# A recommendation tower on one core: rows fetched by SyncE and ScalarE, a pick two tiles wide, and sample couples of 59 columns

### What does this kernel compute?

```
# ids [2048, 27]; 27 tables of 1000 to 125000 rows x 128, float32
e = stack([tbl_f[ids[:, f]] for f in range(27)], axis=1)     # [2048, 27, 128]
inter = einsum('bfd,bgd->bfg', e, e)[:, triu_i, triu_j]      # 351 pairs, k=1
z = concatenate([e.reshape(2048, -1), inter, dense_ctx], 1)  # [2048, 3823]
h = maximum(z @ W_top1 + b_top1, 0)                          # [2048, 512]
h = maximum(h @ W_top2 + b_top2, 0)                          # [2048, 256]
y = h @ W_top3                                               # [2048, 1]
```

### Which lines change?

Feature 25 is fetched by SyncE in nine tiles in place of four, with the row numbers in SBUF (32 read at a time) and two rows behind each weight load in the start. ScalarE fetches feature 24 of tiles 8 and 15, two or three rows behind the copies of each group, and issues the loads of the context and of the pick's row numbers. The pick is made for two tiles at once (tiles 2 to 13): the second tile's columns go into the fourth quarter of the group's bank, and are copied apart for the next tile. Samples lie in couples of 59 columns in place of 64. There are five weight stages for four, the result has 16 columns for 128, and the scratch for GpSimd's DMA descriptors is 2048 for 4096.

```diff
-    STAGES = 4
+    COUPLE = SLOT + NF
+    EMB = P // 2 * COUPLE + SLOT - NF
+    STAGES = 5
+    PICK_TO = TILES - 2
-    FETCH_TILES = [5, 8, 11, 14]
-    LOADED = 16
+    FETCH_TILES = [3, 4, 6, 8, 9, 11, 13, 14, LAST]
+    LOADED = 32
+    FETCH_BLOCK = 2
+    FETCHED_ACT = NF - 3
+    FETCH_ACT_TILES = [8, LAST]
+    FETCH_ACT_FROM = [1, 9]
+    FETCH_ACT_STEPS = [2, 3]
...
-            pick = later("pick", [PICK_ROWS, PICK_CHUNKS, P], F32R)
+            pick = later("pick", [PICK_ROWS, PICK_CHUNKS, 2 * P], F32R)
-        emb = [sb(f"emb_{k}", [P, P, SLOT]) for k in range(2)]
+        emb = [sb(f"emb_{k}", [P, EMB]) for k in range(2)]
-        y = sb("y", [P, P])
+        y = sb("y", [P, TILES])
...
             for n in range(STAGES, len(STAGED)):
                 load_weight(n)
-            sp.wait_ge(w_low_done, len(STAGED))
-            for t in range(PICK_FROM, TILES):
-                load_ctx(t)
-                if t < LAST:
-                    load_pick_ids(t)
-                if (t - 2) // 3 < len(FETCH_TILES):
-                    fetch_rows((t - 2) // 3, (t - 2) % 3)
+                for _ in range(FETCH_BLOCK):
+                    rows = fetch_row(number, rows)
+                    number += 1
+            for number in range(number, len(FETCH_TILES) * P):
+                rows = fetch_row(number, rows)
...
+            def fetch_rows_act(t, g, rows):
+                ...
+                step = FETCH_ACT_STEPS[n]
+                b0 = ((t - FETCH_ACT_FROM[n]) * GROUPS + g) * step
+                for b in range(b0, min(b0 + step, P)):
+                    if b % LOADED == 0:
+                        rows = load_rows_act(n, b)
+                    act.dma_start(fetched_act[b:b + 1, :], tables[FETCHED_ACT][bass.ds(rows[b % LOADED], 1), :]).then_inc(
+                        rows_fetched_act, 16)
+            def copy_next(t):
+                if t > PICK_FROM:
+                    act.wait_ge(group_used, t * GROUPS)
+                nc.scalar.activation(next_high[:], next_bank_of(t), ACT.Copy).then_inc(next_high_done, 1)
+                act.wait_ge(round_done, t * ROUNDS)
+                nc.scalar.activation(emb_columns(t + 1, PICKED, 1), by_couple(next_bank_of(t).unsqueeze(1)), ACT.Copy).then_inc(next_copied, 1)
...
-                if g == GROUPS - 1 and picked_in(t):
-                    pick_rows(t, bank_of(t, g)[:, FEATS - 1, :])
+                if g == GROUPS - 1 and picks_start(t):
+                    pick_rows(t, p_group[ORDER.index((t, g)) % 2][:, FEATS - 1:FEATS + 1, :])
...
-                        b = h * 2 * ROWS_Q + 2 * (r * BLOCKS + j)
-                        x = emb[t % 2][:, b:b + 2, :]
+                        at = (h * ROWS_Q + r * BLOCKS + j) * COUPLE
+                        x = emb[t % 2][:, at:at + 2 * SLOT]
                         last = nc.tensor.matmul(
                             bank[h * 2 * SLOT:(h + 1) * 2 * SLOT, j * 2 * NF:(j + 1) * 2 * NF],
-                            x.rearrange("p b f -> p (b f)"), x[:, :, 0:NF], start=True, stop=True)
+                            x, x.rearrange("p (b f) -> p b f", f=SLOT)[:, :, 0:NF], start=True, stop=True)
...
-    nc = bacc.Bacc("TRN2", target_bir_lowering=False, num_devices=1, dynamic_dma_scratch_size=4096)
+    nc = bacc.Bacc("TRN2", target_bir_lowering=False, num_devices=1, dynamic_dma_scratch_size=2048)
```

More of the change, by code:

```diff
@@ L58, in dlrm_tower @@
     WRAP = DELTAS
-    WIDE = NF + WRAP
-    STAGES = 4
+    WIDE = NF + WRAP - 1
+    STAGES = 5
     SEQUENCE = [0, 1, 2, 3, 4, 5, 6, "pairs", 7, 8]
@@ L68, in dlrm_tower, with picks_start, picked_before, gathered_feats @@
     PICK_FROM = 2
+    PICK_TO = TILES - 2
     PICK_ROWS = tables[PICKED].shape[0] // PICK_CHUNKS
     assert PICK_ROWS * PICK_CHUNKS == tables[PICKED].shape[0] and PICK_ROWS <= P
-    picked_t = ids_rows.rearrange("(t b) -> t b", b=P)
+    picked_t = ids_rows.rearrange("(t b) -> t b", b=2 * P)
     FETCHED = NF - 2
-    FETCH_TILES = [5, 8, 11, 14]
-    FETCH_PARTS = [0, 48, 96, P]
+    FETCH_TILES = [3, 4, 6, 8, 9, 11, 13, 14, LAST]
     FETCH_ROWS = tables[FETCHED].shape[0]
-    LOADED = 16
-    def picked_in(t):
-        return PICK_FROM <= t < LAST
-    def gathers_in(t, g):
-        return FEATS - (g == GROUPS - 1) * (picked_in(t) + (t in FETCH_TILES))
+    LOADED = 32
[4 more added lines that the diff above has]
+    FETCH_ACT_STEPS = [2, 3]
+    def picked_in(t):
+        return PICK_FROM <= t < PICK_TO
+    def picks_start(t):
+        return picked_in(t) and t % 2 == 0
+    def picked_before(t):
+        return picked_in(t) and t % 2 == 1
+    def gathered_feats(t, g):
+        if g < GROUPS - 1:
+            return range(FEATS)
+        return [k for k in range(FEATS) if not (g * FEATS + k == PICKED and picked_in(t))
+                and not (g * FEATS + k == FETCHED and t in FETCH_TILES)
+                and not (g * FEATS + k == FETCHED_ACT and t in FETCH_ACT_TILES)]
     ids_t = ids.rearrange("(t p) f -> p t f", p=P)
@@ L111, in later @@
                 return late.enter_context(nc.sbuf_tensor(name, shape, dt))
-            pick = later("pick", [PICK_ROWS, PICK_CHUNKS, P], F32R)
-            pick_ids = [later(f"pick_ids_{k}", [PICK_ROWS, P], I32) for k in range(2)]
+            pick = later("pick", [PICK_ROWS, PICK_CHUNKS, 2 * P], F32R)
+            pick_ids = later("pick_ids", [PICK_ROWS, 2 * P], I32)
             hid2 = later("hid2", [P, HID2], F32)
+        with nc.sbuf_tensor("y_rows", [TILES, P], F32) as y_rows:
+            pass
         stage_room = sb("stage_room", [P, STAGES, HID1])
@@ L119, in dlrm_tower @@
         fetched = sb("fetched", [P, 2, D])
+        fetched_act = sb("fetched_act", [P, D])
+        next_high = sb("next_high", [P, P], F32R)
+        next_low = sb("next_low", [P, P], F32R)
         table_row_sb = sb("table_row_sb", [PICK_ROWS, PICK_CHUNKS], I32)
         idx = sb("idx", [P, TILES, NF], I32)
+        fetch_ids_sb = sb("fetch_ids_sb", [2 * TILES, P], I32)
         gathered = sb("gathered", [P, RING, FEATS, D])
-        emb = [sb(f"emb_{k}", [P, P, SLOT]) for k in range(2)]
+        emb = [sb(f"emb_{k}", [P, EMB]) for k in range(2)]
         emb_high = sb("emb_high", [P, SPLIT, FEATS, P], F32R)
@@ L156, in dlrm_tower @@
         ctx_loaded = [sem(f"ctx_loaded_{k}") for k in range(2)]
-        pick_ids_loaded = [sem(f"pick_ids_loaded_{k}") for k in range(2)]
+        pick_ids_loaded = sem("pick_ids_loaded")
+        next_high_done = sem("next_high_done")
+        next_copied = sem("next_copied")
+        next_low_done = sem("next_low_done")
+        fetch_ids_loaded = sem("fetch_ids_loaded")
         y_stored = sem("y_stored")
         pick_done = sem("pick_done")
+        rows_fetched_act = sem("rows_fetched_act")
         rows_fetched = [sem(f"rows_fetched_{k}") for k in range(2)]
@@ L209, in ring_slot, with emb_columns, by_couple, next_bank_of @@
             return (t * GROUPS + g) % RING
+        def emb_columns(t, f, n):
+            return bass.AP(emb[t % 2], f, [[EMB, P], [1, n], [COUPLE, P // 2], [SLOT, 2]])
+        def by_couple(bank):
+            return bank.rearrange("p f (k u) -> p f k u", u=2)
         def bank_of(t, n):
             return p_group[ORDER.index((t, n)) % 2][:, 0:FEATS, :]
+        def next_bank_of(t):
+            return p_group[ORDER.index((t, GROUPS - 1)) % 2][:, FEATS, :]
+        def feats_in(t, g):
+            return FEATS - 1 if g == GROUPS - 1 and picked_before(t) else FEATS
         def occupant_before(t, n):
@@ L226, in diagonals @@
         def diagonals(first, rows):
-            return bass.AP(products, ROWS_Q + first * (ROWS_Q + 1),
+            return bass.AP(products, first * (ROWS_Q + 1),
                            [[WIDE * ROWS_Q, P], [ROWS_Q + 1, rows], [ROWS_Q, DELTAS]])
@@ L259, in load_weight, with load_rows, fetch_row @@
                 sp.dma_start(dst, src).then_inc(w_loaded[slot], 16)
[L261 to L268, removed]
-                    sp.wait_ge(group_transposed, FETCH_TILES[n - 2] * GROUPS + GROUPS)
[L270 to L282, removed]
+            def load_rows(n, b):
+                at = FETCH_TILES[n]
+                _, rows = nc.values_load_multi_w_load_instructions(
+                    fetch_ids_sb[at:at + 1, b:b + LOADED], engines=[mybir.EngineType.SP], min_val=0, max_val=FETCH_ROWS - 1,
+                    skip_runtime_bounds_check_because="ids are row numbers of the table")
+                return rows
+            def fetch_row(number, rows):
+                n, b = number // P, number % P
+                if b == 0 and n >= 2:
+                    sp.wait_ge(group_transposed, FETCH_TILES[n - 2] * GROUPS + GROUPS)
+                if b % LOADED == 0:
+                    rows = load_rows(n, b)
+                sp.dma_start(fetched[b:b + 1, n % 2, :], tables[FETCHED][bass.ds(rows[b % LOADED], 1), :]).then_inc(
+                    rows_fetched[n % 2], 16)
+                return rows
```

(123 more changed lines are left out.)

1 line of the change is left out of this document (removed).

### What does the profiler show before the change?

The page is one execution under the profiler, slowest core; times in us unless marked ns, Lnnn a source line. Parts: engine busy times, 40 slices in busy tenths (PEclk is TensorE's granted clock), DMA queues, the critical chain, the costliest instruction groups (busy, mean ns, idle before and its releaser), DMA issues.

```text
span 696.2 us, 12647 instructions
## 1 busy us (share of the span) xinstructions
PE 581.9 (84%) x4420; PEld 462.6 (66%) x4420; DVE 241.1 (35%) x491; ACT 246.2 (35%) x488; POOL 407.4 (59%) x419
## 2 busy tenths in 40 slices
PE   0557888989989697998969899697998989989897
PEld 0446666757767575785857777586786767778685
DVE  3233252514324151242414324151242415134255
ACT  3345344225333332333324243232333334243342
POOL 6756675665656467475655756567375666757300
PEclk9958898989989898898989999799899999999998
DMA  7546221121111111111111211111111111111100
GB/s 193 172 128 181 71 71 40 47 51 39 49 43 48 39 44 51 32 51 44 48 43 36 51 40 48 42 44 51 32 48 43 48 43 50 47 39 47 31 1 2
DMA packets 27041, 38.80 MB, mean 56 GB/s; under 512 B 12455, under 2 KB 16504, under 8 KB 26978
## 3 DMA queue, kind: packets, MB, share of 16 engines
q0 software_dynamic: 13280, 27.22, 15.1%
q1 hardware_dynamic: 13698, 10.77, 5.3%
HBM read 37.96 MB, written 0.01 MB: 55 GB/s over the span
## 4 chain that ended last, share of the span: by engine, by line
PE 61%; issue 16%; another core or an unknown queue 11%; ACT 6%; DVE 3%; DMA 2%; POOL 1%; SPq 0%; DVEq 0%; ACTq 0%
PE p_hid L668 14%; PE p_hid L669 13%; PE p_hid L670 13%; PE p_prod L735 8%; PE p_group L638 7%; ACT emb L351 4%; PE p_hid_t L700 2%; PE p_group L626 2%; PE p_group L625 1%; ACT emb_high L344 1%; PE p_group L655 1%; DMA gathered<-tbl_dram,idx 1%; POOL gathered L320 1%; DVE emb_low L469 1%
## 5 line engine op out<-in xcount | busy, mean ns | idle before, releaser
L320 POOL DMA_INDIRECT gathered<-tbl_dram,idx x415 | 407.2, 981 | 249.4 <-issue 101.7
L668 PE MATMUL p_hid<-w_high,emb_high 128*128 128x512 f32 x432 | 193.4, 448 | 2.9 <-issue 2.6
L670 PE MATMUL p_hid<-w_high,emb_low 128*128 128x512 f32 x432 | 178.8, 414 | 3.6 <-issue 3.6
L669 PE MATMUL p_hid<-w_low,emb_high 128*128 128x512 f32 x432 | 178.4, 413 | 3.8 <-issue 3.4
L469 DVE TENSOR_TENSOR emb_low<-p_group,emb_high 128x384 fp32r<-128x384 f32 x144 | 79.1, 557 | 179.2 <-ACT emb L351 137.3
L344 ACT ACTIVATE emb_high<-p_group 128x384 fp32r<-128x384 f32 x144 | 71.2, 495 | 159.0 <-remote 86.9
L477 DVE COPY prod<-p_prod 32x216 f32<-32x216 f32 x124 | 47.4, 382 | 223.7 <-ACT prod L370 182.5
L351 ACT ACTIVATE emb<-p_group 128x384 f32<-128x384 f32 x144 | 124.3, 864 | 0.0
L638 PE MATMUL p_group<-identity,gathered 128*128 128x128 f32 x415 | 80.1, 301 | 40.4 <-issue 21.4
L735 PEld LDWEIGHTS p_prod<-emb 128*64 128x64 f32 x1984 | 75.1, 148 | 58.1 <-issue 52.8
L735 PE MATMUL p_prod<-emb 128*64 128x54 f32 x1984 | 86.7, 236 | 31.5 <-issue 30.4
(11 more groups left out here) (73 smaller groups left out, 384.4 us busy)
## 6 DMA issues: line engine op xcount, KB each, us to landing
fetched<-tbl_dram SPq DMA_DIRECT2D x512, 0.5 KB
w_stage<-w_dense_dram SPq DMA_DIRECT2D x27, 256.0 KB
gathered<-tbl_dram,idx POOLq DMA_INDIRECT x415
pick_ids<-ids_rows_dram SPq DMA_DIRECT2D x13, 62.5 KB
w_stage<-w_pairs_dram SPq DMA_DIRECT2D x3, 252.0 KB
w_stage<-w_dram SPq DMA_DIRECT2D x2, 256.0 KB
w_stage<-tbl_dram SPq DMA_DIRECT2D x2, 250.0 KB
ctx_sb<-ctx_rows_dram SPq DMA_DIRECT2D x16, 13.5 KB
```

The costliest lines, as they stand in the source:

```text
L320: pool.indirect_dma_start(gathered[:, slot, k, :], None, tables[f], bass.IndirectOffsetOnAxis(ap=idx[:, t, f:f + 1], axis=0),).then_inc(gr ...
L668: nc.tensor.matmul(dst, high, w_high, start=start, stop=False)
L669: nc.tensor.matmul(dst, high, w_low, start=False, stop=False)
L670: return nc.tensor.matmul(dst, low, w_high, start=False, stop=stop)
```

### How long did it take before?

| | |
|---|---|
| time, median of 3 | 708.17 us (707.75 to 710.82) |
| profiled execution | 697.94 us, span 696.2 us |
| TensorE matmul busy | 581.9 us (84%) |
| TensorE weight load busy | 462.6 us (66%) |
| VectorE, ScalarE busy | 241.1 us, 246.2 us (35% each) |
| GpSimd busy | 407.4 us (59%) |
| mean granted TensorE clock | 0.913 |

### What was expected?

TensorE was taken to bound the kernel from about 60 us on; 47.2 - 27.6 - 0.3 = 19.3 us off it, perhaps 1 or 2 us from the start, and 2 us allowed for late copies and clock, gave 689 us, range 681 to 701.

### Did it help?

Run time went up by 20.4%.

The changed kernel takes 850.38 us (843.03 to 854.83, ten runs) and the kernel before 706.83 us (ten runs): a ratio of 1.204, 95% interval 1.199 to 1.210. It is 144 us slower. The profiled executions differ by 155.4 us (span 851.6 against 696.2). In the last experiment a few executions of both kernels lay over 1.5% above the fastest and are left out of its times and ratios.

The account below looks back on a forecast made before the run.

Parts of the forecast that it names:

- SyncE's rows: SyncE's queue: 1152 row issues at about 0.25 us, some 290 us of a queue with 600, beside the path.
- The wide pick: TensorE's pick: 208 matmuls taking 47.2 us become 96 of 288 ns, 27.6 us; 19.3 us off after 0.3 for tile 14.
- The gain: TensorE bounds the kernel from about 60 us on, so the 19.3 us taken off it is what counts.
- ScalarE's rows: ScalarE, 35% busy, gets 256 row issues; 2 us allowed for late copies and a lower granted clock.
- the fifth stage: In the start, where ScalarE waits for weights, a fifth weight stage may give 1 or 2 us back.
- The strongest way to the other side: GpSimd's 73.1 us of remote waits double with halved descriptor room, making it the limit: about 712 us; slower 0.06.

Follow-up runs that it names:

- the last experiment: The changed kernel with no row fetched by SyncE or ScalarE, GpSimd making all 420 gathers; 694.5 us, 0.9991 of the kernel before.

### Why was the prediction wrong?

The forecast was 689 us (681 to 701), with a chance of 0.88 that the change is faster. The measured time is 850.4 us, a ratio of 1.204.

**SyncE's rows were priced at 0.25 us each, 290 us of a queue with 600, and called beside the path. This is the step that failed.** The main cause of the slowdown is that SyncE can't issue 1152 rows with numbers from registers in the time that TensorE takes: the trace after has 146.1 us of TensorE's waits for them, of 155.4 us that the profiled execution is longer. With four fetched tiles in place of nine and all else as changed, the kernel took 710.3 us; with eight, 783.3 us; with nine at row numbers fixed in the program, which leaves out the register path and fetches other rows of the table, 695.9 us. The kernel before took 699.9 us beside them. The price was near the median of the DMA instruction, 225 ns. The pace is the time from the first row to the last, less the waits, over their number: 0.70 us after, and 0.83 us in the trace before, where 512 rows ran from 105.1 to 576.5 us with 46.7 us of waits in between. Of the 0.83 us, 0.18 are loads of row numbers from DRAM, which the change makes cheaper. Even with none of them, that trace gives 1152 x 0.65 = 749 us from 13 us on, where the rows start after the change: a last row near 762 us and, with the 24 us that follow the last row after, an end near 786, not 689. The gaps between a queue's instructions count, and a median leaves them out.

In the trace after, a row with its number from a register takes 0.41 us without a pause, 0.07 more with the number loads, and pauses of 0.70 us at a time bring it to 0.70. Where TensorE and the other engines stood idle (724.8 to 761.0 us) the pauses are gone and the pace is 0.48; where they worked (520 to 560 us) it is 0.82. So the price also depended on the work beside it. What the pauses wait for stays open.

**The wide pick was to save 19.3 us of TensorE's matmuls (208 of 128 columns against 96 of 256, by their mean lengths); it gave 11.** 269 to 288 ns is the reported length of one matmul, and they overlap. The timelines (start, us) of the kernel before and of the changed one with four fetched tiles, at the same clock level (2.4 GHz), show what a matmul really takes from the next:

```profile
346.54 0.28 PE L625 MATMUL p_group<-pick,table_high 125*128 125x128 f32 x1
346.65 0.28 PE L626 MATMUL p_group<-pick,table_low 125*128 125x128 f32 x1
```

```profile
313.05 0.29 PE L722 MATMUL p_group<-pick,table_high 125*128 125x256 f32 x1
313.17 0.28 PE L723 MATMUL p_group<-pick,table_low 125*128 125x256 f32 x1
```

They start every 0.11 us with 128 columns and every 0.12 with 256. Sixteen take 1.74 us (345.47 to 347.21) and 1.93 us (312.56 to 314.49), so 13 x 1.74 - 6 x 1.93 = 11.0 us is saved. That the wide matmul costs hardly more was right, the amount was not. The Trainium skill (Perfetto Trace Analysis, Per-instruction lifecycle) says that the end of a TensorE instruction is estimated from its size and a delay of SBUF; these rows agree that length is not cost.

**The gain was said to reach the end. It did not.** With no row fetched by either queue, the kernel took 694.5 us against 695.1 us for the kernel before on that chip, ratio 0.9991 (0.996 to 1.002): TensorE was busy 11.1 us less and idle 10.4 us more. Its own pauses before the product matmuls were 65.0 us for 30.4, but those before its other instructions fell: from 101 to 660 us all of its own pauses went from 59.5 to 65.1 us. Its waits for VectorE's low part rose there from nothing to 10.7 us, and those for the pairs fell from 6.7 us to nothing. Fetching no rows does not bring any of this back, so it does not come from the other queues' row instructions. Whether the wide pick, its extra copies, the couples of 59 columns or the mere order of instructions causes it was not tried.

**ScalarE's rows were allowed 2 us, for late copies and clock together; they cost about 6.** With four tiles fetched by SyncE behind the weight loads, taking ScalarE's 256 row fetches away moved the kernel from 1.0144 (1.007 to 1.022) to 1.0055 (1.001 to 1.010) of the time before. The intervals just overlap, and the one run with nine tiles at fixed row numbers kept ScalarE's rows at 695.9 us, against 699.9 before, so the 6 us are no fixed price.

**The start was expected to gain 1 or 2 us by the fifth stage; it lost 6.** Two row fetches behind each weight load spaced the loads, and ScalarE waited 40.8 us for weights (8.1 before); the first pair matmul came at 107.5 us and not 101.1. With four fetched tiles and no row fetched between the loads the wait was 7.6 us and that matmul came at 102.6 us, so no gain of the fifth stage shows there either.

**The strongest way to the other side was the wrong one.** It was GpSimd, with half the room for its gather descriptors, at 712 us. Its remote waits went from 73.1 us in 48 to 76.5 us in 46, that is, hardly moved. A SyncE that comes late was not among the ways named.

### What carries over to other kernels?

Before work is moved to a queue "that has time", take its pace from the trace as last start minus first start, less the waits, over the count, never the median of one instruction, and set count times pace against the deadline of each consumer. Count only the waits between those two starts, and look at the pace where the other engines work, not where they wait. The same goes for TensorE: price a matmul by the distance of starts in a timeline, not by its reported length. And cut work can come back as idle time in another place; look at busy and idle together, over all lines and not one.

### What did the runs show of the hardware?

- SyncE's queue pauses for 0.70 us at a time between and in single-row DMAs and their register instructions, and the profile shows no releaser. The pace was 0.70 us a row with three instructions and number loads, 0.42 us with one and none.
- The pauses come when the other engines run: none in some 220 instructions of SyncE while the others were near idle (0.48 us a row, 724.8 to 761.0 us), and 0.82 us a row while they worked (520 to 560 us). The Trainium skill (Runtime: NRT & Kernel Launch, Instruction fetch mechanics) has the fetch of instructions hidden behind their issue. The idle stretch agrees; whether the pauses elsewhere are fetch, no run here settles.
- 32 row numbers from SBUF take SyncE 2.14 us (median), 67 ns each. Before the change 16 from DRAM took 1.77 us behind 1.10 us for the load of their address, 182 ns each.
- After the long idle stretches TensorE's granted clock is at the 1.2 GHz level: the transpose behind such a wait took 476 ns (median of nine), where the transposes of gathered rows take 273 (median).
